# Cross-attention and gated feed-forward in slots: K for two batches at once, integer weights staged apart, and identity products in the first turn

## The diff under test

The list of eight steps a turn becomes a list of 32 slots a turn for all engines: `LAG` gives each kind of work its slot after the batch's own start, `EVERY` the distance of its parts, `SHIFT` exceptions for single batches. On each engine the work of a slot is issued in the order of the code. K is computed for two batches in one set of products, from a context tile that holds both. The three integer weights have a staging buffer each (`y`, `x1`, `x_res` before their first use); ScalarE rounds the integers straight into the high part, VectorE subtracts for the low part (GpSimd did), and GpSimd looks for a low part that isn't zero by squares and sums (VectorE did, with a reduction). The memset of the ones rows moves from GpSimd to VectorE, and loads of x and of some weights are issued in another order. `WARM` makes TensorE multiply the identity by itself, 67 products in all, at given slots up to the second turn; nothing reads the result.

```diff
-JOBS = [
-    (0, "k", 0, 2, 0), (0, "gateup", 3, -3, 1), (0, "normT1", 0, 2, 2),
-    (1, "wo", 0, -2, 0), (1, "gateup", 4, -3, 1), (1, "shift", 0, 0, 2),
...
-STEPS = 8
+TURN = 32
+JOBS = [
+    ("k", 0, -59, 3), ("normT1", 0, -56, 1), ("q", 0, -51, 1), ("v", 0, -45, 0),
+    ("shift", 0, 9, 2), ("attQ", 0, 56, 3), ("attQ", 1, 56, 1), ("attT", 0, 61, 3),
+    ("wo", 0, 69, 0), ("normT2", 0, 84, 2), ("gateup", 0, 87, 2),
...
+    ("down", 0, 113, 3), ("down", 1, 118, 1),
+]
+LAG = {
+    "load x": -103, "load ctx": -94, "stats1": -78, "rsqrt1": -75, "var1": -75, "ctx lo": -72, "ctx hi": -71,
+    "norm1": -61, "k hi": -59, "normT1 hi": -57, "k rest": -56, "normT1 lo": -55, "k rows": -52, "k mid": -46,
...
+    "A": -22, "max": -19, "load x_res": -11, "shift rows": -1, "bias x_res": 4, "shift hi": 10, "shift lo": 13,
+    "exp": 21, "B": 21, "pv": 34, "pv copy": 37, "rsum": 57, "att": 58, "attT hi": 62,
...
+    "y": 117, "store": 157,
+}
+START = {
+    "load wv": -115, "load wo": -57, "load bv": -124, "load bo": -29, "weight q": -64, "weight o": -30,
+    "weight v": -42, "ones rows": -44, "load wg": -70, "load wu": -65, "load wd": -73, "int hi": (-42, -26, -24),
+    "int lo": (-36, -29, -20), "look": (-30, -26, 6), "tell": 31, "sum": 36, "told": 32, "read": 68,
+}
+SHIFT = {
+    "A": {3: -1, 15: -2},
...
+}
+WARM = {-59: 10, -56: 2, -51: 5, -40: 12, -24: 4, -22: 18, -18: 2, -14: 2, -10: 2, -6: 2, -2: 2, 2: 2, 6: 2}
+def when(kind, ahead, every, parts):
+    steps = {}
+    for n in range(BATCHES):
+        for k in range(parts):
+            steps.setdefault(TURN * n + ahead + k * every + SHIFT.get(kind, {}).get(n, 0), []).append((n, k))
+    return steps
...
-        ctx_raw = sb("ctx_raw", [P, RING, CC, NKV])
-        ctxT = sb("ctxT", [P, 2, CC, NKV], F32R)
+        ctx_raw = sb("ctx_raw", [P, 2, CC, 2, NKV])
+        ctxT = sb("ctxT", [P, 2, CC, 2, NKV], F32R)
...
-        raw_i = y[:].bitcast(I32).rearrange("p r t c -> p (r t c)")
-        raw_f = x1[:].rearrange("p r t c -> p (r t c)")
+        raw_int = [y[:].bitcast(I32).rearrange("p r t c -> p (r t c)"), x1[:].bitcast(I32).rearrange("p r t c -> p (r t c)"),
+                   x_res[:].bitcast(I32).rearrange("p r t c -> p (r t c)")]
...
-                nc.scalar.activation(raw_f, raw_i, ACT.Copy).then_inc(gint_f, 1)
-                act.wait_ge(gint_f, k + 1)
-                nc.scalar.activation(w[:, 0].rearrange("p c n -> p (c n)"), raw_f, ACT.Copy).then_inc(gint_hi, 1)
+                nc.scalar.activation(w[:, 0].rearrange("p c n -> p (c n)"), raw_int[k], ACT.Copy).then_inc(gint_hi, 1)
...
+            def integer_weight_lo(k, w):
+                dve.wait_ge(gint_hi, k + 1)
+                flat = w[:, 1].rearrange("p c n -> p (c n)")
+                nc.vector.tensor_tensor(flat, raw_int[k], w[:, 0].bitcast(F32).rearrange("p c n -> p (c n)"),
+                                        ALU.subtract).then_inc(gint_lo, 1)
...
+                    nc.gpsimd.tensor_tensor(wide_one, piece, piece, ALU.mult).then_inc(wide_got, 1)
...
                 elif kind == "k":
-                    pe.wait_ge(ctx_lo, count(n, 1, 1))
+                    pe.wait_ge(ctx_lo, n // 2 + 1)
                     for m in range(CC):
-                        last = product(ps[:, m * NKV:(m + 1) * NKV],
-                                       [(wk[:, a, c, m * P:(m + 1) * P], ctxT[:, b, c]) for a, b in PARTS for c in range(CC)])
+                        last = product(ps[:, m * 2 * NKV:(m + 1) * 2 * NKV],
+                                       [(wk[:, a, c, m * P:(m + 1) * P], ctxT[:, b, c].rearrange("p b k -> p (b k)")) for a, b in PARTS for c in range(CC)])
...
-            def turn(i):
-                for g in range(STEPS):
...
+            def step(i):
+                for _ in range(WARM.get(i, 0)):
+                    nc.tensor.matmul(ps_o[:, 1, 0:P], ident[:], ident[:], start=True, stop=True)
...
+                for n, ga in due("A", i, GROUPS):
...
+                for n, gb in due("B", i, GROUPS):
...
+                for kind, idx, n, bank in jobs_at(i):
...
+                for n, half in due("pv", i, 2):
```

More of the change, by code:

```diff
@@ L3 @@
 from contextlib import ExitStack
+from functools import lru_cache
 F32 = mybir.dt.float32
@@ new lines @@
+EVERY = {
+    "rsum": 1, "k rows": 4, "q rows": 1, "exp": 4, "A": 4, "B": 4, "max": 4, "pv": 16, "pv copy": 15,
+    "tanh": 4, "gate": 4, "hid": 4, "hid hi": 4, "hid lo": 2, "y": 4,
+}
[4 more added lines that the diff above has]
+}
@@ new lines @@
+SHIFT = {
+    "A": {3: -1, 15: -2},
+    "B": {1: -1},
+    "att": {1: -3},
+    "attQ": {0: 3, 1: -2},
+    "attT": {0: 3},
+    "attT hi": {0: 2},
+    "ctx hi": {0: -2},
+    "ctx lo": {0: -10, 2: -9},
+    "exp": {1: -2},
+    "hid lo": {14: 3},
+    "k rest": {2: 1},
+    "k rows": {2: 1},
+    "max": {15: -1},
+    "norm1": {3: -5},
+    "normT1": {3: -4},
+    "normT1 hi": {3: -4},
+    "normT2": {14: -2},
+    "pv": {0: 2},
+    "pv copy": {1: -1},
+    "q mid": {1: 7},
+    "q rest": {0: 5},
+    "q rows": {2: -3},
+    "q third": {15: -17},
+    "rsqrt2": {15: -3},
+    "rsum": {1: -4},
+    "shift lo": {0: -1, 1: -2},
+    "stats1": {2: -6},
+    "stats2": {0: 1},
+    "wo": {14: -3},
+    "x1": {1: 1},
+}
@@ L32, in count, with jobs_at @@
+def jobs_at(step):
+    return [(kind, idx, n, bank) for kind, idx, ahead, bank in JOBS for n, _ in when(kind, ahead, 0, 1).get(step, []) if kind != "k" or n % 2 == 0]
 def count(n, per, k):
@@ L45, in at_least, with steps @@
         eng.wait_ge(sem, value)
-def turns(turn):
+def steps(step):
     for i in range(FIRST, LAST + 1):
-        turn(i)
+        step(i)
 def build(nc, x, ctx, wqT, bq, wkT, bk, wvT, bv, woT, bo, temp, tempc, wgT, wuT, wdT, out):
@@ L78, in build @@
     assert CC == 2 and QT == 2 and H * 16 == C and FC == 6 and NB == 16
-    assert H == HG * STEPS and AG * NKV <= 512
+    assert H == HG * GROUPS and AG * NKV <= 512 and NB == BATCHES
     es = ExitStack()
@@ L208, in job_count @@
         def job_count(kind, idx, n):
[L210 to L224, removed]
+            return n // 2 + 1 if kind == "k" else count(n, per_batch.get(kind, 1), idx + 1)
+        before, holder = {}, {}
+        for step in range(FIRST, LAST + 1):
+            for kind, idx, n, bank in jobs_at(step):
+                before[kind, idx, n] = holder.get(bank)
+                holder[bank] = kind, idx, n
         def bank_of(kind, idx):
-            return next(ps_w[bank] for _, k, x_, _, bank in JOBS if (k, x_) == (kind, idx))
-        def hidden_chunk(i, g):
-            return (i - 2, g - 5) if g >= 5 else (i - 3, g + 3) if g <= 2 else (None, 0)
+            return next(ps_w[bank] for k, x_, _, bank in JOBS if (k, x_) == (kind, idx))
         def wait_hidden_lo(eng, n, f):
@@ L274, in _ @@
             load_weight("q", wqT)
[L275 to L290, removed]
@@ L292, in turn, with stack @@
-            def turn(i):
[L293 to L298, removed]
-                    for part in range(2):
[L300 to L310, removed]
+            def stack(kind, n, part, t, dst, arrived, parts):
+                at_least(sp, b_full, count(n - RING, GROUPS, GROUPS))
+                sp.wait_ge((hi, mid, lowest)[part][kind], job_count(kind, 0, n))
+                src = t[:, part, :, n % 2] if kind == "k" else t[:, part]
+                for r in range(len(parts)):
+                    if parts[r] == part:
+                        sp.dma_start(dst[n % RING][r * D:(r + 1) * D], src).then_inc(arrived[n % RING], 16)
@@ new lines, in step @@
+            def step(i):
+                if i == START["load wv"]:
+                    load_weight("v", wvT)
+                if i == START["load wo"]:
+                    load_weight("o", woT)
+                if i == START["load bv"]:
+                    sp.dma_start(bv_row[:], row(bv).to_broadcast([P, C])).then_inc(bv_in, 16)
+                if i == START["load bo"]:
+                    sp.dma_start(bo_row[:], row(bo).to_broadcast([P, C])).then_inc(bo_in, 16)
+                for n, _ in due("load ctx", i):
+                    if n > 0 and n % 2 == 0:
+                        load_ctx(n)
+                for n, _ in due("load x", i):
+                    if n > 0:
+                        load_x(n)
+                for n, _ in due("shift rows", i):
+                    sp.wait_ge(emptied["shift"], count(n, 1, 1))
+                    for part in range(2):
+                        sp.dma_start(qs[n % RING][KS_ROWS + part:KS_ROWS + part + 1], shiftT[:, part]).then_inc(shift_in[n % RING], 16)
+                for n, part in due("k rows", i, 3):
+                    stack("k", n, part, k3, ks, ks_in, K_PARTS)
+                for n, _ in due("load x_res", i):
+                    at_least(sp, emptied["wo"], count(n - RING, 1, 1))
+                    if n == 0:
+                        sp.wait_ge(gint_lo, 3)
```

(176 more changed lines are left out.)

377 lines of the change are left out of this document (135 added, 242 removed), and 1 row of the table LAG.

## The program it belongs to

```python
# x (16, 256, 256), ctx (16, 120, 256), 16 heads of 16; float32; integer weights w_* in -127..127
def xattn(query, ctx):
    Q, K, V = query @ Wq.T + bq, ctx @ Wk.T + bk, ctx @ Wv.T + bv      # split into heads
    attn = softmax(einsum('bhqd,bhkd->bhqk', Q, K) * 16 ** -0.5 / temperature)
    return einsum('bhqk,bhkd->bhqd', attn, V) @ Wo.T + bo             # heads joined again
def ffn(x):                                                           # wg, wu, wd = w_* / 127
    return (silu(x @ wg.T) * (x @ wu.T)) @ wd.T                       # 256 -> 768 -> 256
x = x + xattn(layernorm(x), ctx)
x = x + ffn(layernorm(x))
```

## The kernel as it stood

| quantity | before |
|---|---|
| median of 3 runs (lowest to highest) | 433.49 us (426.45 to 436.25) |
| profiled execution: time, span | 427.05 us, 425.0 us |
| PE busy, share of the span | 377.5 us, 89% |
| DVE / ACT / POOL busy | 302.3 / 262.6 / 175.7 us |
| granted TensorE clock, mean | 0.947 |
| chain that ended last, share of PE | 75% |

### Its profile

One profiled execution on the slowest core, in us unless ns is written; L12 is line 12 of the kernel. 1 busy time (PEld: TensorE's weight loads), 2 busy tenths in 40 slices (PEclk: granted clock), 3 DMA queues, 4 the chain that ended last, 5 costly groups with the idle time before them and its releaser, 6 DMA issues.

```text
span 425.0 us, 9875 instructions
## 1 busy us (share of the span) xinstructions
PE 377.5 (89%) x3458; PEld 334.1 (79%) x3458; DVE 302.3 (71%) x746; ACT 262.6 (62%) x599; POOL 175.7 (41%) x304
## 2 busy tenths in 40 slices
PE   3574768889999999999999999999999989798865
PEld 3563636779898989898989898989898869696754
DVE  6754727677787878878888878787878767454752
ACT  3255464677676767676776777677767556565441
POOL 5635353253535352625353444444353432322421
PEclk9856857999999999999999999999999999899999
DMA  6979465581737362655546372717171700000000
GB/s 160 205 160 184 94 81 101 76 138 35 129 71 125 75 129 72 108 91 101 100 92 109 83 118 74 125 44 156 39 125 30 133 26 27 28 26 9 18 26 27
DMA packets 49413, 37.70 MB, mean 89 GB/s; under 512 B 21712, under 2 KB 48848, under 8 KB 49360
## 3 DMA queue, kind: packets, MB, share of 16 engines
q1 hardware_dynamic: 48032, 34.63, 43.2%
q10 hardware_dynamic: 1328, 2.36, 1.6%
HBM read 14.04 MB, written 4.19 MB: 43 GB/s over the span
## 4 chain that ended last, share of the span: by engine, by line
PE 75%; ACT 7%; DVE 6%; POOL 5%; issue 3%; DMA 2%; SPq 1%; ACTq 0%; DVEq 0%
PE ps_w L733 29%; PE ps_w L726 11%; PE ps_o L864 7%; PE ps_b L843 7%; PE ps_a L831 6%; PE ps_w L718 6%; PE ps_w L745 5%; PE ps_w L766 3%; ACT xn L440 2%; POOL rstd L345 1%; DVE hid L694 1%; ACT x L407 1%; ACT probs L458 1%; PE ps_w L752 1%; SPq L290 1%
## 5 line engine op out<-in xcount | busy, mean ns | idle before, releaser
L733 PE MATMUL ps_w<-xn2T,wg 128*128 128x256 f32 x384 | 99.2, 293 | 2.5 <-DVE hid L698 2.1
L352 POOL TENSOR_TENSOR hidT<-hid,hidT 128x256 fp32r<-128x256 f32 x80 | 58.3, 735 | 89.1 <-ACT hidT L448 89.0
L458 ACT ACTIVATE probs<-ps_b 120x512 f32<-120x512 f32 x128 | 75.4, 589 | 31.7 <-PE ps_b L843 29.8
L733 PE MATMUL ps_w<-xn2T,wu 128*128 128x256 f32 x384 | 94.1, 279 | 0.0
L624 DVE TENSOR_REDUCE negmax<-ps_a 128x4 f32<-128x480 f32 x128 | 82.2, 646 | 1.5 <-PE ps_a L831 1.5
L472 ACT ACTIVATE tanh_g<-ps_w 128x256 f32<-128x256 f32 x96 | 36.5, 380 | 64.6 <-PE ps_w L733 63.8
L733 PEld LDWEIGHTS ps_w<-xn2T,wg 128*128 128x128 f32 x384 | 72.1, 188 | 3.7 <-DVE hid L698 2.8
L733 PEld LDWEIGHTS ps_w<-xn2T,wu 128*128 128x128 f32 x384 | 72.3, 188 | 0.0
L694 DVE SCALAR_TENSOR_TENSOR hid<-tanh_g,ps_w 128x256 f32<-128x256 f32 x96 | 39.9, 416 | 31.6 <-ACT tanh_g L472 30.4
L733 PE MATMUL ps_w<-wd,hidT 128*128 128x256 f32 x384 | 57.7, 297 | 3.8 <-DVE hidT L654 2.5
L843 PE MATMUL ps_b<-qs,ks 98*120 98x256 bf16 x256 | 51.6, 283 | 7.6 <-DMA qs<-shiftT 3.8
(11 more groups left out here) (90 smaller groups left out, 634.3 us busy)
## 6 DMA issues: line engine op xcount, KB each, us to landing
qs<-q SPq DMA_DIRECT2D x96, 128.0 KB, 5.0
ks<-k SPq DMA_DIRECT2D x96, 60.0 KB, 2.4
x_tok<-x SPq DMA_DIRECT2D x16, 256.0 KB, 5.4
x_res<-x SPq DMA_DIRECT2D x16, 256.0 KB, 3.7
out<-y SPq DMA_DIRECT2D x16, 256.0 KB, 4.8
ctx_raw<-ctx SPq DMA_DIRECT2D x16, 120.0 KB, 5.4
y<-wgT ACTq DMA_DIRECT2D x1, 768.0 KB, 8.3
y<-wuT ACTq DMA_DIRECT2D x1, 768.0 KB, 4.6
```

The costliest lines, as they stand in the source:

```text
L352: nc.gpsimd.tensor_tensor(hidT[:, 1, f], hid[:, f % 2], hidT[:, 0, f].bitcast(F32), ALU.subtract).then_inc(hid_lo, 1)
L458: nc.scalar.activation(probs[0:NKV, e % PROBS], ps_b[0:NKV], ACT.Exp).then_inc(exp_done, 1)
L733: last = nc.tensor.matmul(dst, lhsT, rhs, start=(start and k == 0), stop=(stop and k == len(terms) - 1), skip_group_check=True)
```

## On the chip

Change in run time: -3.1%.

The changed kernel takes 416.04 us (median of 4 runs, 414.42 to 417.83) against 431.31 us (426.45 to 436.25) before, where a fourth run of 429.14 us has moved the median from 433.49. The ratio is 0.969 with a 95% interval of 0.963 to 0.975; it is taken over fast runs alone, so it isn't the quotient of the two medians. The profiled execution took 417.83 us (span 415.7 us).

A forecast was written before the change was run, and what follows sets the result against it. It took a full TensorE to bound 95 to 340 us and engines waiting for one another to bound 30 to 75 us. 9 + 15 + 2 = 26 us below the profiled 427.05 gave 401, stated as 404 us, likely 388 to 421.

The forecast's parts named there:

- 9 us for K: Full TensorE stretch: K's products for two batches at once save near 0.57 us a batch, 9 us over sixteen.
- 15 us for the first turns: First turns: holding the clock, moving integer-weight work and loading earlier together save 15 us.
- 2 us for the drain: Drain, 68.57 us busy of 85: it keeps its depth; its shifted slots may give 2 us.
- Its last step: From 401 us, off the profiled run, to 404 us, as the median before was some 6 us above that run.
- The price: K for two batches: twelve products of 240 columns cost about 1.43 us in place of 2.58.
- Order alone gains nothing on a full engine: Full TensorE stretch, 95 to 340 us: the slot lists add no TensorE work, and order alone gains nothing.
- took the integer weights off GpSimd: First turns: GpSimd's 3.45 us subtraction moves to VectorE for each of three weights; ScalarE's extra pass goes.
- up to 10 us on holding it: 30 to 75 us: TensorE's 30.45 us busy at clock 0.67 would be 20.4 us at 1.00.
- 19 forecast: TensorE at the start: 67 identity products take about 19 us, to be fitted into idle time.
- earlier loads: First turns: earlier loads share in the 15 us saving with the clock and the weights, without a size of their own.
- The other side: TensorE, each turn: fixed order puts unready work ahead, 2 us a batch, 32 us, about 446 us; slower by over 2%: 0.06.

## Review

### Why the prediction was half right and too low

The prediction said 404 us (388 to 421); the kernel takes 416.04 us against 431.31 before. It named the side, and the time lies in its range, but it forecast about twice the gain. Of its three terms, 9 us for K came about as forecast, 15 us for the first turns became a loss of 5.5 us, and 2 us for the drain became 7.6 us. The first turns are counted up to the first gate and up chunk of the first batch, the drain from the tenth batch's last gated chunk to the end, both in the profiled executions. It is partly luck that the total isn't further off, as the drain gave 5.6 us more than the prediction had a reason for. Its last step is loose too: it puts the median 6 us above the profiled run, which makes 407 us of its 401, and says 404.

**The main cause of the measured gain is K for two batches at once.** Before, twelve products of 120 columns for each batch took 1.29 us on a TensorE that was busy all the time; after, twelve products of 240 columns for two batches take 1.35 us. With K's products split again into 120 columns and everything else as changed, the kernel took 427.9 us, 0.997 of before with an interval of 0.994 to 1.000: the gain is gone. K isn't all that changed the time. The drain gained 7.6 us and the first turns lost 5.5 us, and as these two nearly cancel, the net gain is near K's alone. The prediction had this step, 0.57 us a batch and 9 us in all. A pair of batches went from 44.0 to 42.9 us, 0.55 us a batch, and undoing it cost 8.3 us between the profiled executions and 11.9 us between the medians. The price came from a row of twelve products of 256 columns, 1.43 us, which the prediction took for the Q projection; the trace has them as the output projection's, of the same shape, so nothing hangs on that. The rows also say why doubling the columns is nearly free: 1.29 us for twelve products is 107.5 ns each, and 1.35 us is 112.5 ns each, so columns aren't what paces the shorter ones. The Trainium skill, "TensorE: Matmul & The Clock Gate", section "LDWEIGHTS (loading the stationary operand)", counts the time of a weight load by the weight's columns, at 1.2 of them a nanosecond; an estimate by it for 128 columns is 106.7 ns, close to the 107.5 ns from product to product at granted clock 1.00. The trace's own records of these weight loads last 192 ns (the median) and so overlap; that the weight load sets the pace is not shown.

**Order alone gains nothing on a full engine.** That held: with K split again a pair of batches took 44.1 us in the new slots against 44.0 us in the old steps.

**The step that failed is the 15 us for the clock, the weights and the earlier loads in the first turns.** They gained nothing; the first gate and up chunk began at 95.07 us against 89.56 us, 5.5 us later. The prediction took the integer weights off GpSimd (its 3.45 us subtraction goes to VectorE) and didn't price what the same change puts there: the search for a low part that isn't zero, twenty dependent operations, most of 1.0 to 1.4 us, that hold GpSimd for 25.8 us between 30 and 61 us. The context's low part and the norms of the next batches stand behind them. With the search back on VectorE, where it is three reductions of 1.75 us, the kernel took 409.8 us, 6.3 us less, and the chunk began at 89.31 us. That is the loss undone, and still none of the 15 us gained: the chunk is back at the time of before. The largest parts of the chain of the first 100 us were then the DMAs of Q's rows (14.7%) and DMA issues on SyncE (10.7%), which none of the prediction's terms name. The prediction also put nothing for the three memsets that move to VectorE; they lie on the chain from 18.70 to 24.37 us, and what they cost wasn't tried, so how the loss is shared between the search and what stands ahead of it stays open. The Trainium skill, "GPSIMD Engine Reference", section 3.1 "Elementwise — side-by-side cycle accounting", has GpSimd nearly twice as slow as VectorE at an addition of two tiles. The trace agrees: 1.26 us for its addition of 128x512 against 0.69 us for a VectorE subtraction of that shape.

**The clock was the wrong thing to count on.** The prediction put up to 10 us on holding it. The identity products took 21.6 us of TensorE (19 forecast). With them the granted clock between 25 and 75 us was 0.80, against 0.66 before, but without them it was 0.68 and the kernel took 416.8 us, no different. So busy time at a low clock was no loss there, which fits a TensorE that isn't what the others wait for. With the search back on VectorE the kernel took 412.4 us without the products and 409.8 us with them. The ranges overlap, so there the clock may be worth 2 to 3 us, which isn't shown; one execution without the products was granted 0.90 between 25 and 75 us all the same. The third part of that step, earlier loads, also went the other way: the three weight loads, issued together at 5.6 to 7.2 us, delayed x of batch 1 to 17.5 us. With them moved later its statistics began at 12.29 us, and the time was 414.1 us, 2.0 us less with ranges that overlap.

**The drain was under-sized.** The prediction gave it 2 us; from the tenth batch's last gated chunk to the end that stretch became 7.6 us shorter. 5.7 us of it are idle time of TensorE, and 1.3 us are K of one batch, which now lies ahead of the stretch. Two waits for the DMA of the shift rows, 3.8 us, are gone. Without the slot exceptions of the last two batches that stretch was 114.2 us against 113.8, and with K's products split it was 114.4 us, which leaves the order that all batches share. That is shown by elimination only; which slot does it wasn't tried.

**The other side**, a fixed order that holds ready work back in each turn, didn't come: in the full stretch TensorE was busy 234.93 of 235 us. In the first turns, though, such an order is what the search made on GpSimd.

The profiled traces differ by 9 us and the medians by 15 us. The remaining 6 us is the spread of the runs, 426 to 436 us before, which no trace here explains. It goes with the granted clock: of further runs of the kernel before, six at a mean of 0.932 to 0.936 took 430.1 to 432.1 us, and eleven of twelve at 0.943 to 0.955 took 426.7 to 429.6 us. Which of the two follows from the other isn't shown.

### What to carry to other kernels

When a change moves work from one engine to another, write down for each engine what leaves and what comes, operation by operation, and price both: the engine that gets a chain of small dependent steps can become the wait of everything queued behind them. Where an engine is full, count its products and look whether a wider one costs more at all; that term could be read from two rows, and it came about as forecast. Before counting on a higher clock in a stretch, look whether the stretch waits for that engine; here it didn't, and the higher clock gave nothing that the runs show.

### What was unexpected of the hardware

GpSimd and VectorE slow each other down. In the kernel after, GpSimd's operations on 128x512 that ran beside VectorE's subtractions took over twice their time (2.68 us for the addition and 2.57 us for the multiplication, against 1.28 and 1.04 us later):

```profile
32.76 2.68 POOL L431 TENSOR_TENSOR hid<-hid,tanh_g 128x512 f32<-128x512 f32 x1
35.51 2.57 POOL L429 TENSOR_TENSOR tanh_g<-wg 128x512 f32<-128x512 f32 x1
38.16 1.28 POOL L431 TENSOR_TENSOR hid<-hid,tanh_g 128x512 f32<-128x512 f32 x1
39.59 1.04 POOL L429 TENSOR_TENSOR tanh_g<-wu 128x512 f32<-128x512 f32 x1
```

and two of the three subtractions there were slowed too. VectorE's order of time in the kernel after:

```profile
30.37 1.41 DVE L600 TENSOR_TENSOR wo<-probs,wo 128x512 fp32r<-128x512 f32 x1
31.71 2.59 DVE L667 TENSOR_TENSOR wu<-x,wu 128x1536 fp32r<-128x1536 int32 x1
...
35.43 1.76 DVE L667 TENSOR_TENSOR wd<-x_res,wd 128x1536 fp32r<-128x1536 int32 x1 [0.53 <-ACT wd L493]
```

The same three with the search off GpSimd:

```profile
29.36 0.69 DVE L577 TENSOR_TENSOR wo<-probs,wo 128x512 fp32r<-128x512 f32 x1
...
31.63 1.75 DVE L644 TENSOR_TENSOR wu<-x,wu 128x1536 fp32r<-128x1536 int32 x1
...
35.68 1.75 DVE L644 TENSOR_TENSOR wd<-x_res,wd 128x1536 fp32r<-128x1536 int32 x1
```

With GpSimd free the first two took 0.69 and 1.75 us in place of 1.41 and 2.59 us, so their slowing is the search's doing. The third kept its time, 1.76 against 1.75 us, while GpSimd's multiplication beside it took 2.57 us; why it was GpSimd alone that gave way there isn't shown. The Trainium skill, "GPSIMD Engine Reference", section 1 "Specifications", says that GpSimd shares its SBUF interfaces with VectorE and contends with VectorE instructions that have two SBUF inputs; these three have, and the trace agrees, though not each time on both sides.
